# A four-layer kernel: FP4 rounding by exponent bits, normalizations moved into the stage in front, gates set at other points, and other counts of zero matmuls

### What is the reference?

```python
# after each sublayer: x = layernorm(x + f(x))
h = (x - mu) * rsqrt(var + 1e-5) * ln_scale + ln_bias        # inside the latent attention, layer 1
xn = x * rsqrt(mean(x * x) + eps) * g                          # inside the experts of layer 1

_GRID = [0.0, 0.5, 1.0, 1.5, 2.0, 3.0, 4.0, 6.0]
_MID = [0.25, 0.75, 1.25, 1.75, 2.5, 3.5, 5.0]
def fp4_quant_dequant(x):                                      # layer 3, blocks of 16
    xb = x.reshape(shape[:-1] + (shape[-1] // 16, 16))
    scale = max(max(abs(xb)) / 6.0, 1e-12)
    xn = xb / scale
    q = _GRID[searchsorted(_MID, abs(xn))] * sign(xn) * scale
# last MLP: gate, up = fp4(x) @ fp4(w).T;  y = fp4(silu(gate) * up) @ fp4(w_down).T
```

### What does the change do?

It has five parts. FP4 rounding masks the exponent bits of the scaled value, takes the larger of it and 1.5, multiplies by 2^22, and adds and subtracts the result; signs are kept, so that ScalarE's absolute values and signs and GpSimd's products go, and the reciprocal is of a scale made with a slightly larger sixth. The second normalization of the latent attention and of the second mixture is made in the tail of the stage in front: both reciprocal roots in one power, and a second normalized copy that is transposed there; the transposes are doubled for the latent attention, so that ScalarE and DVE each read a bank of their own. The mixtures set or split their gates at other tiles, the sigmoid router's after tile 0 and the first mixture's low part ahead of a tile's cast. The last stage turns and multiplies its hidden activations by tiles of 128 tokens. The counts of zero matmuls change: 30 become 16 at the window attention's end, 50 and 20 become 38 and 22 in the last stage, 32, 11, 20 and 5 go with the preludes, 6 come in the second mixture after its third tile, 18 become 25 and 8 become 5 at the latent attention's end, and the first mixture's end has 16, 6 and 15 for 18. A ScalarE operation on a pad asks for the sigmoid's table near that end.

```diff
-        self.prog.norm_stats(link, y, self.st, self.mv, self.ve[:], KC, LN_EPS).then_inc(self.ve_done, 1)
+        ins = self.prog.norm_stats(link, y, self.st, self.mv, self.ve[:, 0:KC], KC, LN_EPS)
+        if self.next_eps is not None:
+            ins = self.nc.vector.tensor_scalar(self.ve[:, KC:], self.mv[:, :, 1], 1.0 + self.next_eps, self.next_eps * LN_EPS,
+                                               ALU.mult, ALU.add)
+        ins.then_inc(self.ve_done, 1)
...
+    def dve_next_norm(self, dve):
+        dve.wait_ge(self.rs_done, 1)
+        for t in range(KC):
+            m = self.nc.vector.tensor_scalar(self.next_x[:, t, :], self.out_ps[:, t * D:(t + 1) * D], self.mv[:, t, 0:1],
+                                             self.rs[:, KC + t:KC + t + 1], ALU.subtract, ALU.mult)
...
-    MAGIC = 1.5 * 2.0 ** 22
-    SPLIT = 2.0 ** 22 + 1.0
-    BELOW = 1.0 - 2.0 ** -24
+    SIXTH, SIXTH_UP = 11184811.0 / 2 ** 26, 11184812.0 / 2 ** 26
+    TINY = 1e-12
+    EXPONENT, HALF = 0x7F800000, 0x00400000
+    FAR = 2.0 ** 22
...
-    def act_sign(self, act, src, N, done):
-        act.activation(self.ab[:, 0:N], src, ACT.Abs).then_inc(done, 1)
-        act.activation(self.sg[:, 0:N], src, ACT.Sign).then_inc(done, 1)
-    def pool_signed_scale(self, pool, N, done):
-        pool.tensor_tensor(self.blocks(self.ss[:, 0:N]), self.blocks(self.sg[:, 0:N]), self.wide(self.sc, N),
-                           ALU.mult).then_inc(done, 1)
-    def dve_scale(self, link, src, N, scale_done):
+    def dve_scale(self, link, src, N):
         v, B = self.nc.vector, N // self.BL
         link(v.tensor_reduce(self.am[:, 0:B], self.blocks(src), AX.X, ALU.max, apply_absolute_value=True))
-        link(v.tensor_scalar(self.sc[:, 0:B], self.am[:, 0:B], 1.0 / 6.0, 1e-12, ALU.mult, ALU.max))
-        scale_done(v.reciprocal(self.rsc[:, 0:B], self.sc[:, 0:B]))
-    def dve_scaled(self, link, N, between=idle):
-        v = self.nc.vector
-        v_, u_ = self.v[:, 0:N], self.u[:, 0:N]
-        link(v.tensor_tensor(self.blocks(v_), self.blocks(self.ab[:, 0:N]), self.wide(self.rsc, N), ALU.mult))
-        between(v)
-        link(v.tensor_scalar(u_, v_, self.BELOW, 1.0, ALU.mult, ALU.max))
-    def dve_parts(self, link, N):
-        v = self.nc.vector
-        v.tensor_scalar(self.r[:, 0:N], self.v[:, 0:N], self.BELOW, self.MAGIC, ALU.mult, ALU.add)
-        link(v.scalar_tensor_tensor(self.w[:, 0:N], self.u[:, 0:N], self.SPLIT, self.u[:, 0:N], ALU.mult, ALU.subtract))
-    def dve_sum(self, link, N):
-        v = self.nc.vector
-        u_, w_, r_ = self.u[:, 0:N], self.w[:, 0:N], self.r[:, 0:N]
-        link(v.scalar_tensor_tensor(w_, u_, self.SPLIT, w_, ALU.mult, ALU.subtract))
-        link(v.scalar_tensor_tensor(r_, r_, self.MAGIC + 1.0, w_, ALU.min, ALU.add))
-    def dve_rounded(self, out, N, view=lambda t: t):
-        return self.nc.vector.scalar_tensor_tensor(out, view(self.r[:, 0:N]), self.MAGIC + 1.0, view(self.ss[:, 0:N]),
-                                                   ALU.subtract, ALU.mult)
+        v.tensor_scalar(self.sc[:, 0:B], self.am[:, 0:B], self.SIXTH, self.TINY, ALU.mult, ALU.max)
+        link(v.tensor_scalar(self.up[:, 0:B], self.am[:, 0:B], self.SIXTH_UP, self.TINY, ALU.mult, ALU.max))
+        link(v.reciprocal(self.rsc[:, 0:B], self.up[:, 0:B]))
...
+    def dve_scaled(self, link, src, N):
+        link(self.nc.vector.tensor_tensor(self.blocks(self.v[:, 0:N]), self.blocks(src), self.wide(self.rsc, N), ALU.mult))
+    def dve_far(self, link, N):
+        v, far = self.nc.vector, self.far[:, 0:N]
+        link(v.tensor_scalar(far.bitcast(I32), self.v[:, 0:N].bitcast(I32), self.EXPONENT, self.HALF,
+                             ALU.bitwise_and, ALU.bitwise_or))
+        link(v.tensor_scalar(far, far, 1.5, self.FAR, ALU.max, ALU.mult))
+    def dve_code(self, link, N):
+        v, far, r = self.nc.vector, self.far[:, 0:N], self.r[:, 0:N]
+        link(v.tensor_tensor(r, self.v[:, 0:N], far, ALU.add))
+        link(v.tensor_tensor(r, r, far, ALU.subtract))
+    def dve_rounded(self, out, lo, hi):
+        b = slice(lo // self.BL, hi // self.BL)
+        return self.nc.vector.tensor_tensor(self.blocks(out), self.blocks(self.r[:, lo:hi]),
+                                            self.sc[:, b].unsqueeze(2).broadcast_to([P, b.stop - b.start, self.BL]), ALU.mult)
...
                     pool.tensor_tensor(w_l[:, e % WR, :], w_in[:, e % RAW, :], w_h[:, e % WR, :].bitcast(F32),
                                        ALU.subtract).then_inc(w_low, 1)
-                if rms:
-                    pool.wait_ge(sse, 1)
-                    pool.tensor_tensor(rs[:], ve[:], self.mhalf[:, 0:NTILE], ALU.pow).then_inc(rrs, 1)
...
+                def rms_high(g):
+                    if g:
+                        act.wait_ge(rl_done, g)
+                    act.activation(RH[:, g, :], ps[bG][:], ACT.Copy, scale=gains[:, g:g + 1]).then_inc(rh_done, 1)
+                if rms:
+                    rms_high(0)
                 if router != "mlp":
                     score()
-                if rms:
-                    act.wait_ge(rnt_ps, 1)
-                    for g in range(2):
-                        if g:
-                            act.wait_ge(rl_done, 1)
-                        act.activation(RH[:, g, :], ps[bG][:], ACT.Copy, scale=gains[:, g:g + 1]).then_inc(rh_done, 1)
...
                     if k == 0 and router == "mlp":
                         score()
+                    if rms and k == 3:
...
                 ahead(act, slice(1))
-                for s in range(S if turned else 0):
-                    tail[s].act(act)
+                for s in range(S):
+                    if latent:
+                        act.wait_ge(tail[s].xt_ps, 1)
+                        act.activation(self.XH[:, s * T:(s + 1) * T], act_turn[s][:, 0:T], ACT.Identity, bias=self.latent_ln[:, 1:2],
+                                       scale=self.latent_ln[:, 0:1]).then_inc(tail[s].xh_kept, 1)
+                    else:
+                        tail[s].act(act)
...
-                    pe.wait_ge(rn_done, 1)
-                    for t in range(NTILE):
-                        m = nc.tensor.transpose(ps[bG][:, t * P:(t + 1) * P], xn[:, t, :], self.idF[:])
-                    m.then_inc(rnt_ps, 1)
-                    self.keep_running(ps[bO[1]], 5)
                 for k in range(NU + LAG):
                     if k < NU:
...
                         tail[k - NU].pe_residual()
+                    if rms and k == LAG:
+                        self.keep_running(ps[bO[1]], 6)
...
                     turn_out(s, tmp[:, (NR - 1) % 2, :], True).then_inc(tail[s].y_ps, 1)
-                if turned:
-                    self.keep_running(ps[bH[0]], 16)
-                    for s in range(S):
+                self.keep_running(ps[bH[0]], 16)
+                for s in range(S):
+                    if latent:
+                        if s:
+                            self.keep_running(ps[bH[0]], 6)
+                        pe.wait_ge(tail[s].next_done, 1)
+                        for bank in (act_turn[s], dve_turn[s]):
+                            for t in range(KC):
+                                m = nc.tensor.transpose(bank[:, t * P:(t + 1) * P], tail[s].next_x[:, t, :], self.idF[:])
+                        m.then_inc(tail[s].xt_ps, 1)
+                    else:
                         tail[s].pe(pe)
-                self.keep_running(ps[bH[0]], 8 if turned else 18)
+                self.keep_running(ps[bH[0]], 15 if latent else 8)
...
                 if rms:
-                    link(self.norm_stats(link, self.X, st, mv, ve[:], NTILE, 1.1920929e-07))
-                    link(v.tensor_tensor(st[:, :, 0], mv[:, :, 0], mv[:, :, 0], ALU.mult))
-                    v.tensor_tensor(ve[:], ve[:], st[:, :, 0], ALU.add).then_inc(sse, 1)
+                    rms_low(0)
                 keep_logits()
-                if rms:
-                    dve.wait_ge(rrs, 1)
-                    for t in range(NTILE):
-                        m = v.tensor_scalar(xn[:, t, :], self.X[:, t, :], rs[:, t:t + 1], None, ALU.mult)
-                    m.then_inc(rn_done, 1)
                 choose_first()
-                if rms:
-                    rms_low(0)
                 if router != "mlp":
                     choose_second()
-                if rms:
-                    set_gates()
                 for k in range(NU):
                     hidden = ps[bH[k % HP]][:]
+                    if router == "mlp" and k == GT:
+                        low_gates()
...
                         dve.wait_ge(h_high, k + 1 - scalar_rounded(k))
                     v.tensor_tensor(hl[:, k % HR, :], hidden, hh[:, k % HR, :].bitcast(F32),
                                     ALU.subtract).then_inc(h_split, 1)
-                    if rms and k == 1:
+                    if rms and k == 4:
                         rms_low(1)
                     if router == "mlp" and k == 0:
```

(166 more changed lines are left out.)

65 lines of the change are left out of this document (14 added, 51 removed).

### What did one profiled run look like?

How to read it: one execution, slowest core, us unless ns; L and a number is a source line. 1 busy time by engine, 2 the same in 40 slices (tenths; PEclk the granted TensorE clock), 3 DMA queues, 4 the chain that set the end, 5 groups by cost and what they waited for, 6 DMA issues and landing times. The chain is left out here.

```text
span 504.0 us, 6955 instructions; the slowest of 8 cores (499.9 to 504.0 us)
## 1 busy us (share of the span) xinstructions
PE 439.1 (87%) x2355; PEld 321.2 (64%) x2355; DVE 394.2 (78%) x778; ACT 240.4 (48%) x423; POOL 212.1 (42%) x198
## 2 busy tenths in 40 slices
PE   7979889879999998889999963988788999987883
PEld 5757657758888898767777721322256777756572
DVE  5897577677988864488888669999959888767893
ACT  2340955035355525177776257555407776250420
POOL 2783234244454432423553342777711565313221
PEclk9798989998999999999999975799999999997995
DMA  6730300400000000216220130000003220000000
GB/s 163 205 124 1 85 0 1 167 12 1 0 1 3 1 1 22 85 30 149 86 83 2 42 105 0 0 1 1 1 17 110 84 69 0 1 1 1 1 2 21
DMA packets 10876, 21.16 MB, mean 42 GB/s; under 512 B 3060, under 2 KB 5720, under 8 KB 10776
## 3 DMA queue, kind: packets, MB, share of 16 engines
q1 hardware_dynamic: 10376, 18.72, 12.1%
q0 software_dynamic: 320, 1.84, 1.6%
q10 hardware_dynamic: 144, 0.15, 0.1%
HBM read 20.44 MB, written 0.26 MB: 41 GB/s over the span
## 5 line engine op out<-in xcount | busy, mean ns | idle before, releaser
L1180 DVE TENSOR_TENSOR f_hl<-bank,f_hh 128x512 fp32r<-128x512 f32 x92 | 63.1, 689 | 4.1 <-ACT f_hh L918 1.7
L861 POOL TENSOR_TENSOR f_w_l<-f_w_in,f_w_h 128x1024 fp32r<-128x1024 f32 (+1 forms) x19 | 41.0, 2161 | 45.7 <-ACT f_w_h L887 45.7
L277 PE MATMUL bank<-still 128*128 128x256 bf16 x415 | 53.5, 286 | 2.3 <-PEq L251 1.2
L1171 DVE CAST f_hh<-bank 128x512 fp32r<-128x512 f32 x66 | 45.5, 690 | 11.4 <-ACT bank L909 6.6
L1832 POOL TENSOR_TENSOR m_hc<-m_h,m_cs 128x512 f32<-128x512 f32 x32 | 40.6, 1270 | 25.2 <-DVE m_h L1990 25.2
L277 PEld LDWEIGHTS bank<-still 128*128 128x128 bf16 x415 | 41.9, 103 | 10.4 <-issue 2.6
L874 POOL TENSOR_TENSOR f_acc<-f_acc,f_tmp 128x512 f32<-128x512 f32 x20 | 25.8, 1291 | 53.3 <-DVE f_tmp L1132 53.3
L1914 PE MATMUL bank<-m_hc,idF 128*128 128x512 f32 x64 | 38.5, 698 | 8.6 <-POOL m_hc L1832 8.5
L62 PE MATMUL bank<-f_hh,f_w_h 128*128 128x512 f32 x92 | 40.9, 445 | 4.3 <-DVE f_hl L1180 4.3
L1372 POOL TENSOR_TENSOR a_up_in<-a_up_in 128x256 f32<-128x256 f32 x32 | 24.0, 761 | 48.0 <-DVE a_up_in L1667 47.8
L909 ACT ACTIVATE bank<-bank 128x512 f32<-128x512 f32 x52 | 30.1, 584 | 24.2 <-PE bank L958 24.2
(11 more groups left out here) (389 smaller groups left out, 1133.5 us busy)
## 6 DMA issues: line engine op xcount, KB each, us to landing
f_w_in<-in_f_w SPq DMA_DIRECT2D x19, 512.0 KB, 3.6
a_up_in<-in_a_up SPq DMA_DIRECT2D x5, 512.0 KB, 8.7
f_w_in<-in_f_w SPq DMA_DIRECT2D x8, 256.0 KB, 4.7
m_sel<-in_m_sel POOLq DMA_DIRECT2D x1, 1024.0 KB, 8.8
f_sel<-in_f_sel POOLq DMA_DIRECT2D x3, 256.0 KB, 7.9
a_fw_in<-in_f_w SPq DMA_DIRECT2D x1, 576.0 KB, 3.8
a_cs<-in_a_cs SPq DMA_DIRECT2D x2, 256.0 KB, 7.9
a_wout<-in_a_wout SPq DMA_DIRECT2D x1, 512.0 KB, 11.5
```

Source lines behind the costliest of these rows:

```text
L277: self.nc.tensor.matmul(bank[:, 0:T], self.still[:, 0:P], self.still[:], start=True, stop=True)
L861: pool.tensor_tensor(w_l[:, e % WR, :], w_in[:, e % RAW, :], w_h[:, e % WR, :].bitcast(F32), ALU.subtract).then_inc(w_low, 1)
L1171: v.tensor_copy(hh[:, k % HR, :], hidden).then_inc(h_high, 1)
L1180: v.tensor_tensor(hl[:, k % HR, :], hidden, hh[:, k % HR, :].bitcast(F32), ALU.subtract).then_inc(h_split, 1)
```

### How long did it take before?

| what | value |
|---|---|
| median of 3 runs (lowest, highest) | 505.36 us (505.16, 506.06) |
| the profiled execution's own time | 505.77 us |
| its span on the slowest core (all cores) | 504.0 us (499.9 to 504.0) |
| busy share of the span: PE, DVE, ACT, POOL | 87%, 78%, 48%, 42% |
| mean granted TensorE clock, core 1 | 0.935 |
| latent attention: first instruction | 93.9 us |
| second mixture: first instruction | 209.8 us |
| FP4 MLP: first instruction of DVE; of PE | 467.17 us; 467.17 us |
| last normalization on DVE before it ends | 464.17 us |
| one 128x704 operation: SCALAR_TENSOR_TENSOR; the second TENSOR_SCALAR of each chain | 0.89 us; 0.53 us |
| one 128x256 operation, same two | 0.43 us; 0.29 us |

### What was expected?

The stages are in series, so time saved at their borders comes off the end: 2.2 + 3.1 + 0.5 + 2.0 + 3.5 + 1.3 = 12.6 us off 505.4 gives 492.8 us, range 489 to 498.

### Did it help?

Faster: a run takes 3.2% less time than it did.

| | before | after |
|---|---|---|
| median | 505.71 us (4 runs) | 489.37 us (4 runs) |
| ratio, 95% interval | | 0.9676 [0.966, 0.9693] |
| span of the slowest core | 504.0 us | 487.3 us |
| busy PE, DVE, ACT, POOL | 87%, 78%, 48%, 42% | 88%, 79%, 48%, 42% |
| mean granted clock, slowest core | 0.935 | 0.944 |

The kernel became 16.3 us faster; 12.6 was forecast.

The account below looks back on a forecast made before the run.

Parts of the forecast that it names:

- Normalizations moved into the tail of the stage in front: Latent attention loses 6.0 us at its start, its front tail gains some 3.8: 2.2 net; second mixture: 3.1 net.
- Fewer weight roundings inside the latent attention: Inside the latent attention, rounding of weights loses a little DVE and ScalarE work: 0.5 us.
- The rounding chain: Last stage: cheaper operations on 128x704 and no GpSimd beside the slow TENSOR_SCALAR, plus 0.5 per input: 3.5 us together.
- Fewer zeros at a stage's end: Window attention's end: with 16 zeros instead of 30, both engines end nearly together, saving 2.0 us.
- Moved gates: 0: Setting or splitting the mixtures' gates at other tiles was to change the time by 0 us.
- The last stretch of the last stage: Last rounding's end to statistics, 5.3 us: turning by halves starts PE early and overlaps the copy, saving 1.3 us.
- The rival, a clock lost at the stages' entries: PE at half clock entering two mixture and attention stages loses about 15 us; kernel takes 507; slower given chance 0.03.

### Why was the prediction right, and where it fell short?

The forecast was 492.8 us, by 12.6 us taken off 505.4 in six terms; the kernel took 489.37, 16.3 less than the 505.71 measured beside it. The main cause is that the stages are in series, so that what was taken off the path in one of them came off the whole time: 6.1 us at the starts of two stages, net of what the tails in front gained, 6.25 in the last stage, 2.85 in the first mixture, and 1.64 at the window attention's end. The time lies inside the forecast range of 489 to 498, but close to its lower end: two terms were too small by some 4.5 us together, and the others were off by 0.1 to 0.6 each.

- **Normalizations moved into the tail of the stage in front: right.** The latent attention's own start was to lose 6.0 us and the tail in front to gain 3.8; the traces show 5.99 and 3.21. The second mixture was to lose 4.0 and cost 0.9; they show 4.04 and 0.68. Moving pays because the tail already has the statistics: the copy normalized anew needs two more operations and a wider power, not statistics, a power and a wait of its own at the start of a stage in which PE has nothing else to do. This is read from the two traces; the move itself wasn't undone on the chip. Fewer weight roundings inside the latent attention were put at 0.5 us and gave 0.20.
- **The rounding chain: right in size.** It was to give 3.5 us up to the last rounding and gave 3.35. Its largest single part, 1.06 us, is a TENSOR_SCALAR on 128x704 that took 1.59 us beside a GpSimd multiplication and takes 0.53 without. With three useless GpSimd multiplications put beside the new chain, one TENSOR_SCALAR took 1.57 us again, and the stage up to its last rounding 2.16 us more. The Trainium skill, page "SBUF — State Buffer", section "Who interferes with whom", says that DVE and GpSimd share a pair of ports, and that the one who comes second is blocked for the whole of the other's instruction; by it a tensor_scalar in a two-port mode and a tensor_tensor with both inputs in SBUF can be held. The trace agrees: the TENSOR_TENSOR took 1.47 us for 0.89, and the RECIPROCAL was untouched at 0.43. The forecast described the chain loosely: it has one 0.89 us operation less, three behind the two TENSOR_SCALARs for four, and not two of them and one of 0.53 traded.
- **Fewer zeros at a stage's end: right in kind.** 2.0 us were expected and 1.64 came; the zeros still end 0.8 us behind DVE's last normalization. With 30 zeros put back alone the kernel took 491.19 us, 1.8 more.
- **"Moved gates: 0": this step failed.** It gave 2.85 us. I took an operation that keeps its length and changes places with others to be neutral, and didn't look at who waited for it. DVE's split of the gates' low part released PE's gate broadcast; in PE's order every later matmul stood behind that, so PE idled 1.75 us, against 0.43 now. With the operation put back behind the cast and subtraction of its tile, the stretch took 35.40 us instead of 32.60 and the kernel 490.94 us. Of the 2.8, 1.3 us are the later release and 1.5 the clock, which fell to 1.2 GHz for some 3.5 us behind the wait on five of eight cores in that run; on the three where it stayed at 2.4 GHz the stretch took 33.92. In the kernel before it fell there on seven of eight cores.
- **The last stretch of the last stage: right mechanism, mis-sized, because the clock was left out.** Turning and multiplying the hidden activations by halves of 128 tokens was put at 1.3 us, and the stretch gave 2.90. With the halves alone undone it grew by 1.15, to 3.53, so that the overlap was sized about right. The other 1.75 are the clock: the one core of the kernel before that kept it took 3.53 us for this stretch, where the median core took 5.29. On the slowest core the last 12 matmuls took 2.93 us, at a granted clock of 0.50, and now take 1.60. The row stood in the trace before, beside 1.60 for the same work of the first sequence, and I read over it. PE had idled 2.12 us before the last transposes and 0.96 before the products; it now idles 0.89 and 0.15. Rebuilding the old gaps in the changed kernel (halves undone, 4 zeros for 22) brought back 2.93 us for the products and cost 2.2 us, 491.58 in all. A gap of 2.43 us with the halves kept (8 zeros for 22) left the time at 489.32, with the clock down on two cores of eight; one of 3.05 us, in the run with GpSimd at work, brought it down on all eight.
- **The rival, a clock lost at the stages' entries, hardly came.** It was to cost 15 us. At the latent attention's entry the granted clock stayed at 1.00 on all cores. In the second mixture it fell to 0.50 on three of eight cores (3, 4 and 6), for 3.4 us from some 1.6 us behind the border on, and their time from the first product to the stage's end was that of the others, 71.72 to 71.75 us. The clock as a whole went the other way: its mean on the slowest core rose from 0.935 to 0.944, and in two places of the change the clock gave at least as much as the new order itself (1.5 and 1.3 us, 1.75 and 1.15). The Trainium skill, page "TensorE: Matmul & The Clock Gate", section "What's actually happening", says that what watches PE's activity is free-running and doesn't start anew with a kernel. The traces agree as far as they go: the same wait of 1.76 us left the clock up on three cores and not on five.

Not settled: 0.4 us between the last stretch with the old gaps rebuilt (4.85) and that of the kernel before (5.29). On the slowest core the six transposes account for it (0.88 us for 1.34), but why they kept the clock in one kernel and not in the other isn't shown.

### What carries over to other kernels?

An operation that releases another engine is priced by who waits for it, not by its own length: look for the idle time whose releaser it is, and move it ahead of the operations that release nobody. An idle time of PE of some 2 us can cost nearly its own length a second time (1.76 us of waiting cost 1.5 more), as the matmuls behind it run at half clock, so a row that takes much longer than its twin (2.93 against 1.60, 0.63 against 0.40) should be traced back to the gap in front and counted to whatever closes that gap. Work that a stage does alone at its start is cheaper in the tail in front where its inputs are already there, and zeros at the end of a stage cost whole time as soon as they outlast the other engines.

### What did the runs show of the hardware?

- Whether the clock falls behind an idle time of PE isn't settled by the length of that idle time alone. One of 1.75 or 1.76 us brought it down on seven of eight cores of one kernel and on five of eight of another; one of 2.43 on two of eight; one of 3.05 on all eight. One of 2.12 followed by one of 0.96 did on seven of eight, 2.15 followed by 0.96 on all eight, 0.19 followed by 0.96 on none, and 0.89 followed by 0.15 on none.
- GpSimd at work held up three DVE operations: a TENSOR_SCALAR (0.53 to 1.57 us), a TENSOR_TENSOR from SBUF (0.89 to 1.47), and a TENSOR_SCALAR of only 44 columns (0.19 to 0.72). Each was held for less than one GpSimd operation took (1.56 us on average, 4.68 for three). A RECIPROCAL of 44 columns beside them took its usual 0.43.
- Integer masking of exponent bits by a TENSOR_SCALAR on int32 costs what one on f32 costs: 0.53 us each on 128x704.
